# A scan kernel: ten of 16 inflows on TensorE instead of eight, projections placed earlier, states copied in twos

## The edit

The sets of n are dealt out anew: TensorE has ten (2, 3, 5, 6, 8, 9, 11, 12, 14, 15), GpSimd 0, 1 and 7, VectorE 4, 10 and 13, so a unit has five pairs of diagonal blocks instead of four, with three block tiles as before. On TensorE the projections of `prep` at n = 13, 14 and 15 are issued ahead of `add_up`; at n = 5 the first sums, the turn back of y and the projection of dt are issued ahead of the inflow. The small copies of the last state columns are made for two steps at once, for which the six state tiles become one tensor. The order of the block transfers follows.

```diff
--- before.py
+++ after.py
@@ -29,8 +29,8 @@
 UNITS = 2 * NCH
 STEPS = UNITS * NS
 CG = 4
-BY_G = (0, 1, 6)
-BY_V = (4, 5, 9, 10, 13)
+BY_G = (0, 1, 7)
+BY_V = (4, 10, 13)
 BY_P = tuple(n for n in range(NS) if n not in BY_G + BY_V)
 PAIRS = tuple(BY_P[i:i + 2] for i in range(0, len(BY_P), 2))
 DGS = 3
@@ -242,7 +242,8 @@
                 yz = sb(k, "yz", [P, HF, CH])
                 yo = sb(k, "yo", [P, 4 * D])
                 yt = sb(k, "yt", [P, HF * CH])
-                hh = [sb(k, f"hh{i}", [P, HF, CH]) for i in range(HHS)]
+                hhs = sb(k, "hh", [P, HHS, HF, CH])
+                hh = [hhs[:, i, :, :] for i in range(HHS)]
                 hc = [sb(k, f"hc{i}", [P, HF, CH]) for i in range(HCS)]
                 cs = [sb(k, f"cs{i}", [P, CG, CH]) for i in range(2)]
                 bs = [sb(k, f"bs{i}", [P, BG, CH]) for i in range(2)]
@@ -374,6 +375,7 @@
                     return s // NS * len(by) + sum(n < s % NS for n in by)
 
                 DD_AT = (9, 10)
+                EARLY = (13, 14, 15)
 
                 def turned_count(m, h):
 
@@ -567,22 +569,28 @@
                             turn_dtu(m, 0)
                         if s + 2 < STEPS and by_vector(s + 2):
                             spread_b(s + 2)
-                        if s + 1 < STEPS and by_pe(s + 1) and n not in (10, 11):
+                        if s + 1 < STEPS and by_pe(s + 1) and n not in (LAG + 1, 10, 11):
                             inflow(s + 1)
                         if n == 1:
                             turn_dtu(m, 1)
                         if s in (1, 2, 3):
                             pe.wait_ge(s_xt, s + 1)
                             turn_x(4 + s, s_ng, 4 * s - 4)
+                        if n in EARLY:
+                            prep(m + 1, n)
                         if n == LAG + 1:
                             add_up(s - LAG - 1)
                             if m >= 1:
                                 turn_back(m - 1)
+                            prep(m + 1, n)
+                            if by_pe(s + 1):
+                                inflow(s + 1)
                         if n != LAG and s >= LAG:
                             add_up(s - LAG)
                         if n in (10, 11):
                             inflow(s + 1)
-                        prep(m + 1, n)
+                        if n not in (LAG + 1, *EARLY):
+                            prep(m + 1, n)
                     for s in range(STEPS - LAG, STEPS):
                         add_up(s)
                     turn_back(UNITS - 1)
@@ -738,11 +746,12 @@
                             act.wait_ge(s_yback, HF * m)
                         act.activation(yt[:, :], py[:, :], ACT.Identity).then_inc(s_yt, 1)
 
-                    def keep_state(s):
+                    def keep_states(s):
                         if not followed(s // NS):
                             return
-                        act.wait_ge(s_taken, scanned(s))
-                        act.activation(st[:, s // NS % 2, s % NS, :], hh[s % HHS][:, :, CH - 1], ACT.Identity).then_inc(s_st, 1)
+                        i = s % HHS
+                        act.wait_ge(s_taken, max(scanned(s), scanned(s + 1)))
+                        act.activation(st[:, s // NS % 2, s % NS:s % NS + 2, :], hhs[:, i:i + 2, :, CH - 1], ACT.Identity).then_inc(s_st, 2)
 
                     def roots(tiles, made):
                         act.wait_ge(s_mom, made)
@@ -798,8 +807,8 @@
                             keep_dtu(s // NS, s % NS)
                         if s % NS == PAIRS[0][0] - 1:
                             decays(s + 2)
-                        if s >= 2:
-                            keep_state(s - 2)
+                        if s >= 3 and s % 2:
+                            keep_states(s - 3)
                         if s == 1:
                             keep_pre(1, 1)
                         if s in (0, 2):
@@ -812,7 +821,7 @@
                         prep(s // NS + 1, s % NS)
                         if s % NS == 12 and not is_second(s // NS):
                             double(s // NS)
-                        if s % NS == PAIRS[1][0] - 1:
+                        if s % NS in [own[0] - 1 for own in PAIRS[1:] if own[1] < 10]:
                             decays(s + 2)
                         if s // NS == UNITS - 1:
                             n = s % NS
@@ -826,8 +835,7 @@
                             if 6 <= n < 12:
                                 first = 4 * ORDER[n - 6]
                                 scalar_normed(xn, range(first, first + 4))
-                    keep_state(STEPS - 2)
-                    keep_state(STEPS - 1)
+                    keep_states(STEPS - 2)
                     act.wait_ge(s_mom, mom0 + 7)
                     roots_to(1, pq)
                     act.wait_ge(s_shift, shift0 + 2)
@@ -1137,12 +1145,6 @@
                         sy.dma_start(dg[k % DGS][:, :, :, :].rearrange("p n k q -> p (n k q)"),
                                      blocks[r, 0:P * 8 * HQ].rearrange("(p f) -> p f", p=P)).then_inc(s_dg[k % DGS], 16)
 
-                    def unit_diagonals_in(m, first, end):
-
-                        for i, own in enumerate(PAIRS):
-                            if first <= own[1] < end:
-                                diagonals_in(m * len(PAIRS) + i)
-
                     zero_blocks()
                     rows_out(0)
                     b_in(0, 0)
@@ -1164,10 +1166,14 @@
                             for i in range(1, len(PAIRS)):
                                 diagonals_in(i)
                         else:
-                            unit_diagonals_in(m, 13, NS)
+                            diagonals_in(m * len(PAIRS) + 2)
                         c_in(4 * m + 2)
                         if m + 1 < UNITS:
                             rows_out(m + 1)
+                        if m >= 1:
+                            for i in range(DGS, len(PAIRS)):
+                                diagonals_in(m * len(PAIRS) + i)
+                        if m + 1 < UNITS:
                             b_in(m + 1, 0)
                             for i in range(2):
                                 diagonals_out((m + 1) * len(PAIRS) + i)
@@ -1175,9 +1181,9 @@
                         if m + 1 < UNITS:
                             for i in range(2, len(PAIRS)):
                                 diagonals_out((m + 1) * len(PAIRS) + i)
-                            unit_diagonals_in(m + 1, 0, 9)
+                            diagonals_in((m + 1) * len(PAIRS))
                             c_in(4 * m + 4)
-                            unit_diagonals_in(m + 1, 9, 13)
+                            diagonals_in((m + 1) * len(PAIRS) + 1)
 
                 mamba_tensor()
                 mamba_sync()
```

## The program it belongs to

```python
x0 = x
xn = (x - mean(x)) / sqrt(var(x) + 1e-5) * ln_g + ln_b          # x is (2, 2048, 128)
def _mamba(x, in_w, conv_w, conv_b, xproj_w, dt_w, dt_b, A_log, D, out_w):
    u, z = jnp.split(x @ in_w.T, 2, axis=-1)                    # 256 channels each
    u_pad = jnp.pad(u, ((0, 0), (d_conv - 1, 0), (0, 0)))
    u = sum((u_pad[:, k:k + L, :] * conv_w[:, k] for k in range(d_conv))) + conv_b
    u = jax.nn.silu(u)
    dbc = u @ xproj_w.T
    dt = jax.nn.softplus(dbc[..., :dt_rank] @ dt_w.T + dt_b)
    Bm = dbc[..., dt_rank:dt_rank + d_state]                    # d_state = 16
    Cm = dbc[..., dt_rank + d_state:]
    A = -jnp.exp(A_log)
    dA = jnp.exp(dt[..., None] * A)
    dBu = (dt * u)[..., None] * Bm[:, :, None, :]               # the inflow
    def step(h, inp):
        dA_t, dBu_t, C_t = inp
        h = dA_t * h + dBu_t
        return (h, jnp.einsum('bdn,bn->bd', h, C_t))
    ...
    y = ys.swapaxes(0, 1) + u * D
    return y * jax.nn.silu(z) @ out_w.T
out = x0 + _mamba(xn, forward weights) + reversed(_mamba(reversed(xn), backward weights))
# then layer norm, a routed feed-forward layer, a retention layer and a second routed layer, each with a norm
```

## The kernel as it stood

| | before |
|---|---|
| median time of three runs, us | 1396.59 (1392.94 to 1398.11) |
| profiled execution: its own time, its span, us | 1401.17, 1399.3 |
| busy share of the span: TensorE, VectorE, ScalarE, GpSimd | 91%, 80%, 69%, 74% |
| granted TensorE clock, mean share of full speed | 0.973 |
| GpSimd idle ahead of `times_c`, waiting for a scan, whole span, us | 29.0 + 1.1 |
| ScalarE idle ahead of the copies of projected u and z, 96 to 800 us | 18.7 + 20.0 |
| one add of a unit's output to the residual on GpSimd (L1019), ns | 1282 |

### One profiled run, no edit

How to read it: one execution, slowest core, us unless ns; L and a number is a source line. 1 busy time by engine, 2 the same in 40 slices (tenths; PEclk the granted TensorE clock), 3 DMA queues, 4 the chain that set the end, 5 groups by cost and what they waited for, 6 DMA issues and landing times.

```text
span 1399.3 us, 26828 instructions
## 1 busy us (share of the span) xinstructions
PE 1279.2 (91%) x9446; PEld 946.9 (68%) x9446; DVE 1124.4 (80%) x1846; ACT 968.6 (69%) x1749; POOL 1031.5 (74%) x635
## 2 busy tenths in 40 slices
PE   6899999999999999999998878989998999998995
PEld 2566666667666766666666664669996666667993
DVE  5889999999999999999999975333336788877775
ACT  5989988988888899899888763225555555453443
POOL 2789999999999999999999962603333565573672
PEclk9899999999999999999999889999999999999997
DMA  5444344444434544443444305132117000002323
GB/s 190 135 131 133 121 131 142 124 142 134 143 110 138 142 123 144 138 136 116 140 143 123 136 31 230 44 78 82 56 55 236 2 2 1 1 22 54 91 90 104
DMA packets 133154, 150.14 MB, mean 107 GB/s; under 512 B 78944, under 2 KB 104032, under 8 KB 123312
## 3 DMA queue, kind: packets, MB, share of 16 engines
q1 hardware_dynamic: 128256, 138.63, 32.0%
q0 software_dynamic: 4768, 9.81, 2.2%
HBM read 134.40 MB, written 19.87 MB: 110 GB/s over the span
## 4 chain that ended last, share of the span: by engine, by line
PE 44%; ACT 28%; DVE 14%; issue 7%; POOL 4%; DMA 2%; SPq 0%; DVEq 0%; POOLq 0%; ACTq 0%
ACT da L721 5%; DVE hh L896 5%; PE py L525 5%; ACT pa L726 4%; PE pa L505 3%; ACT L726 3%; PE pq L409 3%; PE bank L1564 3%; PE bank L1574 3%; DVE hh L886 3%; PE bank L1560 2%; ACT ww L648 2%; PE pr L2221 2%; PE bank L1480 2%; PE pq L419 2%
## 5 line engine op out<-in xcount | busy, mean ns | idle before, releaser
L1040 POOL TENSOR_TENSOR hc<-hh,cs 128x1024 f32<-128x1024 f32 x256 | 597.6, 2367 | 30.4 <-DVE hh L886 29.0
L525 PE MATMUL py<-ident,hc 128*128 128x128 f32 x2048 | 273.1, 278 | 27.7 <-ACT yt L739 24.4
L525 PEld LDWEIGHTS py<-ident,hc 128*128 128x128 f32 x2048 | 235.1, 143 | 87.7 <-issue 38.7
L886 DVE TENSOR_TENSOR_SCAN hh<-da,st,pa 128x512 f32<-128x512 f32 x192 | 234.4, 1262 | 13.0 <-PE pa L505 7.1
L896 DVE TENSOR_TENSOR_SCAN hh<-pa,st,hh 128x512 f32<-128x512 f32 x192 | 231.7, 1264 | 6.8 <-ACT pa L726 6.5
L505 PEld LDWEIGHTS pa<-dg,dtut 64*128 64x128 f32 x2048 | 127.5, 189 | 93.5 <-issue 89.9
L726 ACT ACTIVATE pa<-dt,w 128x512 f32<-128x512 f32 x256 | 167.0, 681 | 26.7 <-DVE hh L896 12.9
L505 PE MATMUL pa<-dg,dtut 64*128 64x128 f32 x2048 | 150.8, 286 | 26.1 <-DVE hh L886 9.9
L721 ACT ACTIVATE da<-dt,w 128x512 f32<-128x512 f32 x256 | 168.8, 711 | 0.0
L409 PE MATMUL pq<-xn,w 128*128 128x512 f32 x248 | 125.7, 633 | 3.3 <-ACT xn L755 3.3
L1030 POOL TENSOR_TENSOR hh<-dtu,bs 128x1024 f32<-128x1024 f32 x48 | 112.7, 2361 | 3.9 <-issue 2.8
(11 more groups left out here) (342 smaller groups left out, 2693.6 us busy)
## 6 DMA issues: line engine op xcount, KB each, us to landing
cs<-bcrows SPq DMA_DIRECT2D x64, 1024.0 KB, 5.0
dg<-blocks SPq DMA_DIRECT2D x64, 256.0 KB, 2.9
bs<-bcrows SPq DMA_DIRECT2D x48, 256.0 KB, 3.7
xsorted<-in_pads SPq DMA_DIRECT2D x13, 387.0 KB, 3.9
blocks<-bcrows SPq DMA_DIRECT2D x256, 1.0 KB, 3.4
rot<-in_rot SPq DMA_DIRECT2D x4, 1024.0 KB, 5.0
wx<-in_l_w SPq DMA_DIRECT2D x4, 1024.0 KB, 10.8
ysort<-ytoken SPq DMA_DIRECT2D x14, 256.0 KB, 4.8
```

Source lines behind the costliest of these rows:

```text
L525: i = pe.matmul(py[:, h * CH + kt * P:h * CH + (kt + 1) * P], hc[s % HCS][:, h, t], ident[:, :], is_transpose=True, start=n == 0 and kt == ...
L886: v.tensor_tensor_scan(hh[(NS * m + nj) % HHS][:, h, :], da[q % DAS][:, :], inflows, 0.0 if first else st[:, m % 2, nj, h:h + 1], ALU.mult ...
L1040: g.tensor_tensor(hc[s % HCS][:, :, :], hh[s % HHS][:, :, :], cs[j % 2][:, s % CG, :].unsqueeze(1).broadcast_to([P, HF, CH]), ALU.mult).th ...
```

## Measured

Change in run time: +0.35%.

| | before | after |
|---|---|---|
| median of 34 runs each, us | 1392.87 (1388.77 to 1401.44) | 1398.79 (1393.78 to 1405.24) |
| ratio to before, 95% interval | 1 | 1.0035 (1.0023 to 1.0046) |
| span of the profiled execution, us | 1399.3 | 1396.9 |

The change made the kernel 0.35% slower, some 5 us, where 10 us less had been forecast. The two spans stand in the opposite order, so they must not be subtracted: the profiled execution of before is one of its longest (1401.17 us) and was granted a clock of 0.88 between 38 and 87 us, the one after 0.97 there. The pace of the scan stage can be compared: from 136 to 724 us the granted clock is 1.00 in both.

What follows compares the result with a forecast made beforehand. GpSimd was taken to set the scan stage's pace, with a floor near 47.8 us a unit. Halving its idle time would gain 16 x 0.65 = 10 us: 1396.6 - 10 = 1386 us, range 1375 to 1401.

Steps and rivals of the forecast that it cites:

- The earlier projections spare ScalarE waits, off the path: Scan stage, ScalarE: earlier projections save it waits, off the pace-setting path; no size given for these waits.
- GpSimd sets the pace: Scan stage: GpSimd, busy 48.49 of 50 us, sets the 49.1 us unit; its work is a floor near 47.8 us.
- Two spreads less and two inflows more are a net 1.1 us a unit, so TensorE is nearly as full as GpSimd: Scan stage, TensorE: loses 2 x 0.61 us, gains 2 x 1.17 us, so its 46.2 us a unit become 47.3.
- wait for the copy of y: Scan stage, TensorE: idles 1.5 us a unit for this copy; the inflow of n = 5 now fills part of it.
- 10 us gained, GpSimd's idle time halved: Scan stage: GpSimd's idle time, 1.3 us a unit, shrinks by about half as TensorE takes over; 16 x 0.65 = 10 us.
- The strongest way to the other side: Scan stage: TensorE at 47.3 us plus 2.9 us of waits sets a 50.2 us unit, about 1414 us; slower given 0.15.

## Looking back

### Why the prediction was wrong

**Main cause.** The changed kernel is 0.35% slower because TensorE's projection of the second half of z, at n = 15, was put ahead of the sums (`add_up`) of its step. Both halves of z pass through one PSUM bank. ScalarE's copy of the first half also waits for the sums of n = 10, since it writes over u·D, which these sums still read, and in the new order the second half comes right behind these sums, so TensorE stands still 0.75 us in each unit, in a stretch where it sets the pace. The unit grows by 0.94 us by this; the rest of the change shortens it by 0.64 us, and 0.30 us remain, 49.11 to 49.41. With both halves of z behind the sums again, and all else of the change kept, the kernel took 1381.67 us, 0.74% less than before; with z early and nothing else changed it took 1.21% more than before. With only the second half of z put back the cost was gone too (0.59% less than before).

**"The earlier projections spare ScalarE waits, off the path": this step failed.** It looked at ScalarE's idle time ahead of the copies of u and z, 38.7 us in 14 units, and not at what the copies wait for or at who waits for them. For u it held in part: the wait ahead of its copies fell from 18.7 to 12.9 us, with z early or not. The copy of z had a second condition, the sums of n = 10, and the move put these sums behind the product that it was to bring forward. The copy's wait only changed its releaser, from z to the sums (20.0 and 20.1 us), and TensorE got a wait that it had not had, 9.7 us in 13 units, on the path.

**"GpSimd sets the pace": wrong for the changed kernel, and not borne out for the one before.** It was read from the highest busy share (48.5 of 50 us) and from a period close to its work. With three quarters of one GpSimd add left out of each unit, 0.8 us, the changed kernel's period stayed at 49.4 us and GpSimd idled 0.8 us more. The chain of waits shows a ring, a path that returns to its start once a unit: through ScalarE with four table loads and a few scans of VectorE, a further pair of scans, then TensorE from n = 11 to the next unit's turn of dt·u, 19 us each for ScalarE and TensorE and 6.5 for VectorE. In the kernel before the chain has no GpSimd piece either, but no run took work from GpSimd there. A busy share of 97% left 1.3 us of slack, enough to hide which engine leads.

**"Two spreads less and two inflows more are a net 1.1 us a unit, so TensorE is nearly as full as GpSimd": the sum was wrong.** It priced a spread at 0.61 us, which is one of its two matmul records; 74.1 us for 70 spreads is 1.06 us each. The net is then 2 x 1.17 - 2 x 1.06 = 0.2 us, and 46.2 us become 46.4, not 47.3. The traces agree: between 96 and 780 us the spreads took 31.1 us less and the inflows 31.7 us more, and with z behind the sums TensorE was busy 655.1 of these 684 us, 46.4 us of a unit of 48.47. Its wait for the copy of y shrank from 1.5 to 0.6 us a unit, as had been expected from the inflow of n = 5. The added inflows lie in the first half of the unit, where the chain does not run through TensorE. Order matters there too: with the new sets in the old order of n = 5 the kernel took 6.1% more, as the inflow of n = 6 held up the turn back of y.

**"10 us gained, GpSimd's idle time halved": the size came out for the change without the early z, and that is luck.** There 1392.06 became 1381.67 us and the idle time 8.8 us instead of 17.8. But "about half" was worked out from no row, and the two engines between which it was to be divided, GpSimd as the floor and a fuller TensorE as the brake, were both misjudged; GpSimd idles less because the period is shorter. Of the 0.64 us a unit the state copies in twos seem to give about 0.15; how the rest divides between the sets, the order at n = 5 and the earlier second half of u was not tried apart.

**"The strongest way to the other side: TensorE's waits are all kept, 1414 us".** The right engine and direction, but its work was put too high, and it was another wait: the known ones shrank, and the loss came from a new one that no row of before shows. The conditions of the moved instruction and of its neighbour in the source would have shown it.

### What to carry to other kernels

Before a producer is moved ahead in an in-order queue, write down what its consumer waits for besides it, and what comes next into the same buffer: a product that goes in front of work its own copy depends on gains nothing, and the next user of the buffer pays. Where four engines are 88 to 97% busy, the highest share does not name the pace-setter; follow the chain over one period, or take a known microsecond from the suspect and see whether the period moves. Price a call by its group's busy time over the number of calls, not by the mean of its records: here one call left two. And test the parts of a composite change one at a time: here one part cost 15 us and hid a gain of 10.

### What the runs showed of the hardware

A standstill of TensorE can cost more than its own length. With the new sets alone (ten inflows on TensorE, its order as before), TensorE idled some 4 us at the same place of every unit, 4.02 us in the one shown, and the granted clock then fell from full to 0.50, the level of 1.2 GHz, and came back while TensorE was busy (columns: stretch in us and its length; busy us of TensorE's products, its weight loads, VectorE, ScalarE and GpSimd; granted clock; DMA share; GB/s):

```profile
594.00:600.00 6.00, 2.44 (x20) 1.25 (x18) 4.49 (x4) 5.99 (x12) 6.00 (x3) 0.93 0.48 182
600.00:603.00 3.00, 2.55 (x19) 2.35 (x20) 0.31 (x1) 0.17 (x2) 3.00 (x2) 0.50 0.20 82
603.00:605.00 2.00, 2.00 (x11) 2.00 (x10) 0.00 (x0) 0.00 (x0) 0.48 (x2) 0.50 0.92 391
605.00:607.00 2.00, 2.00 (x15) 1.83 (x13) 1.51 (x3) 0.80 (x2) 1.97 (x1) 0.74 0.80 306
607.00:610.00 3.00, 2.67 (x17) 1.67 (x17) 3.00 (x3) 2.60 (x6) 1.87 (x1) 1.00 0.59 177
```

An inflow took 2.08 us there instead of 1.16, the sums of one step 1.97 instead of 1.04 and the turn back of y 1.91 instead of 1.04, while VectorE and ScalarE waited for them. That is 2.7 us, an estimate of the low clock's part in the 5.55 us that the unit grew, from 49.11 to 54.66 us. In the units around 545 and 655 us the clock fell to 0.50 too. In the changed kernel, with waits of 0.75 us, the clock stood at 1.00 from 136 to 724 us.
